# Attention probability-value sums of a step issued as two halves of 256 queries

**Profiler page.** How to read it: one execution, slowest core, us unless ns; L and a number is a source line. 1 busy time by engine, 2 the same in 40 slices (tenths; PEclk the granted TensorE clock), 3 DMA queues, 4 the chain that set the end, 5 groups by cost and what they waited for, 6 DMA issues and landing times.

```text
span 811.4 us, 12403 instructions
## 1 busy us (share of the span) xinstructions
PE 719.3 (89%) x4800; PEld 222.4 (27%) x4800; DVE 716.5 (88%) x867; ACT 609.2 (75%) x1159; POOL 96.7 (12%) x142
## 2 busy tenths in 40 slices
PE   3665999999999999999999999999999998887665
PEld 3531122222222222222222222222222222333564
DVE  6998999999998999999989999999899997741676
ACT  6562788888888788888888888888888888665044
POOL 5499600000000000000000000000000001210312
PEclk9996899999999999999999999999999999999998
DMA  3000000101010101010101010101010000000001
GB/s 113 14 2 16 11 20 8 24 4 23 4 28 0 22 7 23 4 24 4 27 1 21 8 23 4 24 4 27 1 23 4 14 1 14 1 1 1 0 1 52
DMA packets 40425, 12.26 MB, mean 15 GB/s; under 512 B 35888, under 2 KB 40112, under 8 KB 40368
## 3 DMA queue, kind: packets, MB, share of 16 engines
q1 hardware_dynamic: 40368, 11.49, 6.3%
HBM read 2.29 MB, written 1.05 MB: 4 GB/s over the span
## 4 chain that ended last, share of the span: by engine, by line
PE 70%; DVE 19%; ACT 7%; issue 2%; POOL 1%; DMA 1%; SPq 0%; DVEq 0%; ACTq 0%
PE ps L733 28%; PE ps L779 23%; PE ps L721 12%; DVE mpart L1098 11%; ACT kn_raw L552 4%; PE ps L808 2%; PE ps L645 1%; PE ps L814 1%; ACT xn L453 1%; DMA x<-x_dram 1%; DVE stats L1013 1%; PE ps L744 1%; ACT kn_raw L541 1%; DVE qn_raw L1113 0%; DVE first_raw L1128 0%
## 5 line engine op out<-in xcount | busy, mean ns | idle before, releaser
L1098 DVE TENSOR_REDUCE mpart<-ps 128x2 f32<-128x1024 f32 x512 | 601.2, 1221 | 26.3 <-PE ps L721 21.0
L552 ACT ACTIVATE kn_raw<-ps 128x512 f32<-128x512 f32 x1024 | 532.1, 603 | 122.9 <-PE ps L779 121.6
L779 PE MATMUL ps<-qb,kb 64*128 64x512 bf16 x1024 | 292.7, 385 | 12.4 <-ACT kn_raw L552 9.7
L733 PE MATMUL ps<-kn_raw,vt 128*32 128x512 f32 x2048 | 273.5, 606 | 4.2 <-ACT kn_raw L541 4.1
L721 PE MATMUL ps<-kb,qa 64*128 64x512 bf16 x1024 | 202.1, 390 | 29.3 <-DVE mpart L1098 28.7
L779 PEld LDWEIGHTS ps<-qb,kb 64*128 64x128 bf16 x1024 | 71.5, 93 | 328.0 <-ACT kn_raw L552 270.4
L721 PEld LDWEIGHTS ps<-kb,qa 64*128 64x128 bf16 x1024 | 52.0, 94 | 125.0 <-DVE mpart L1098 114.1
L342 POOL TENSOR_SCALAR ve<-mv 128x4 f32<-128x4 f32 x16 | 4.8, 300 | 657.1 <-DVE mv L1016 656.6
L733 PEld LDWEIGHTS ps<-kn_raw,vt 128*32 128x32 f32 x2048 | 40.3, 108 | 67.4 <-issue 46.6
L645 PE MATMUL ps<-kc,xn 128*128 128x128 f32 x64 | 11.3, 308 | 19.3 <-ACT xn L453 14.8
L485 ACT ACTIVATE kb<-ps 128x1024 bf16<-128x1024 bf16 x16 | 15.7, 1027 | 9.4 <-PE ps L671 9.4
(11 more groups left out here) (118 smaller groups left out, 327.7 us busy)
## 6 DMA issues: line engine op xcount, KB each, us to landing
x<-x_dram SPq DMA_DIRECT2D x4, 256.0 KB, 5.6
qb<-qn_raw SPq DMA_TRANSPOSE x64, 2.4
out_dram<-x SPq DMA_DIRECT2D x4, 256.0 KB, 2.3
qa<-qn_raw SPq DMA_TRANSPOSE x60, 2.4
w<-w_dram SPq DMA_DIRECT2D x1, 641.0 KB, 7.0
w<-w_dram SPq DMA_DIRECT2D x1, 384.0 KB, 5.0
kc<-k_dram SPq DMA_DIRECT2D x1, 192.0 KB, 2.9
```

The lines of the kernel that those rows point to most:

```text
L552: act.activation(probs[:, j % PROBS, :], ps[:, bank(key), :], ACT.Exp, scale=SCALE).then_inc(ring_used, 1)
L733: last = pe.matmul(ps[32 * h:32 * h + 32, B_OUT, :], vt[:, kt, HQ * (n % QUADS) + h, :], probs[:, j % PROBS, :], start=(kt == 0 and n % 2 ...
L779: pe.matmul(ps[:, bank(key), :], kb[rows, 2 * (n % QUADS) + h // 2, kt * P:(kt + 1) * P], qb[rows, n % 2, h // 2, :], start=True, stop=Tru ...
L1098: dve.tensor_reduce(mpart[:, n % 2, t, 2 * pr:2 * pr + 2, j], ps[:, B_PAIR + 2 * pr:B_PAIR + 2 * pr + 2, :], AX.X, ALU.max).then_inc(pair_ ...
```

**Old kernel.**

- median of 3 runs: 816.46 us (816.07 to 817.91)
- profiled execution, its own time: 813.18 us
- its span: 811.4 us
- TensorE (PE) busy: 719.3 us, 89%
- VectorE (DVE) busy: 716.5 us, 88%
- ScalarE (ACT) busy: 609.2 us, 75%
- granted TensorE clock, mean: 0.976

**Task.**

```python
x = x + _L0_attn_a_ref(_layernorm(x), qkv_w, qkv_b, proj_w, proj_b)
# inside _L0_attn_a_ref, B, N, C = 1, 2048, 128; H, D = 16, 8
attn = jnp.einsum('bhnd,bhmd->bhnm', q, k) * scale
attn = jax.nn.softmax(attn, axis=-1)
out = jnp.einsum('bhnm,bhmd->bhnd', attn, v)
```

**Change tried.** Before, a step of TensorE is: sums (512 queries, 4 heads), scores 0 and 1, the second max pair, score 2, the first max pair of the next step, score 3. After, it is: sums of queries 0 to 255, scores 0 and 1, the second max pair, sums of queries 256 to 511, scores 2 and 3, the first max pair of the next step. The step that opens the bank's accumulation and the one that closes it keep their sums in one piece, in the first place.

```diff
-            def sums(g):
+            def sums(g, half):
 
                 n, kt = divmod(g, STEPS)
-                if kt == 0 and n >= 1 and n % 2 == 0:
-                    pe.wait_ge(ot_s, n // 2)
-                pe.wait_ge(ring_used, ring(("scores", n, kt, HQ - 1)))
+                if half == 0:
+                    if kt == 0 and n >= 1 and n % 2 == 0:
+                        pe.wait_ge(ot_s, n // 2)
+                    pe.wait_ge(ring_used, ring(("scores", n, kt, HQ - 1)))
+                opens, closes = kt == 0 and n % 2 == 0, kt == STEPS - 1 and n % 2 == 1
+                if opens or closes:
+                    if half == 1:
+                        return
+                    cols = slice(0, CW)
+                else:
+                    cols = slice(half * (CW // 2), (half + 1) * (CW // 2))
                 for h in range(HQ):
                     j = g * HQ + h
-                    last = pe.matmul(ps[32 * h:32 * h + 32, B_OUT, :], vt[:, kt, HQ * (n % QUADS) + h, :],
-                                     probs[:, j % PROBS, :], start=(kt == 0 and n % 2 == 0),
-                                     stop=(kt == STEPS - 1 and n % 2 == 1))
-                last.then_inc(pv_s, 1)
+                    last = pe.matmul(ps[32 * h:32 * h + 32, B_OUT, cols], vt[:, kt, HQ * (n % QUADS) + h, :],
+                                     probs[:, j % PROBS, cols], start=opens, stop=closes)
+                if cols.stop == CW:
+                    last.then_inc(pv_s, 1)
...
                 if g >= LAG:
-                    sums(g - LAG)
+                    sums(g - LAG, 0)
                 scores(n, kt, (0, 1))
                 if ahead < UNITS * STEPS:
                     max_scores(ahead, 1)
-                scores(n, kt, (2,))
+                if g >= LAG:
+                    sums(g - LAG, 1)
+                scores(n, kt, (2, 3))
                 if ahead + 1 < UNITS * STEPS:
                     u = (ahead + 1) // STEPS
                     if (ahead + 1) % STEPS == 0:
                         pe.wait_ge(queries_s[u % 2], turned_by(u, 1))
                     max_scores(ahead + 1, 0)
-                scores(n, kt, (3,))
                 for key in beside(n, kt):
                     do_beside(key)
...
             for g in range(UNITS * STEPS - LAG, UNITS * STEPS):
-                sums(g)
+                for half in range(2):
+                    sums(g, half)
```

**Estimate beforehand.** VectorE, at 2.37 us a step, was taken to bound the steady steps, above TensorE's 2.28, so they keep their length; about half of VectorE's 21 us idle time returns: 816.5 - 10 = 807 us, range 798 to 828.

**Effect.** Change in run time: -4.9%.

The kernel takes 776.93 us (median of 4 runs, 772.94 to 777.23) where before took 816.27 us (4 runs, 813.06 to 817.91): a ratio of 0.951, 95% interval 0.947 to 0.955, or 39 us less. The direction was forecast, a quarter of the size was.

The account below looks back on a forecast made before the run.

Parts of the forecast that it names:

- The direction: Whole kernel: forecast faster by over 0.2%, chance 0.60; within 0.2%, 0.15; slower by over 0.2%, 0.25.
- The step that failed: Attention loop: VectorE, at 1.18 us a reduction and 2.37 us a step, sets the steady steps, which keep their length.
- That the last score no longer waits behind ScalarE: TensorE's step: the last score stops waiting behind ScalarE; listed among TensorE's savings, with no size of its own.
- That about half of the 21 us that VectorE waits for TensorE comes back, 10 us: VectorE's idle time in the whole kernel: about half of 21 us comes back, taken as 10 us off 816.5.
- TensorE's wait for the stored sums: Where TensorE waits for the stored sums (0.59 us), some of VectorE's idle time was to remain.
- the better fit of the transposes: Between max pairs standing 1.1 to 1.25 us apart, the 0.63 us of transposes was to fit mostly.
- That a half takes 0.58 us and a step of TensorE 2.28 us: TensorE's step: half the sums 0.58 us, the step 2 x 0.58 + 2 x 0.23 + 2 x 0.33 = 2.28 us.
- the two last scores side by side: TensorE's step: the last two scores run beside each other, listed among TensorE's savings without a size of its own.
- the 0.10 us: TensorE's step: cost of one more switch between scores and sums, by which 0.31 us exceeds 0.21.
- The strongest way to slower: 256-column sums held up by 16 weight loads and fillings: half 0.75 us, step 2.62, kernel about 830; slower overall, chance 0.25.
- uneven pairs starve VectorE: Loop before: pairs 0.44 then 1.95 us apart; work put into the long stretch starves VectorE, 21.0 us in the whole kernel.

**Why it came out faster, and by four times what was forecast.**

The main cause: with the sums whole, each steady step held a wait of about 0.18 us of TensorE for a PSUM bank of the score ring. The ring has three banks, so a step's last score needs the bank of its first, and ScalarE's exponential freed it only 1.08 us after that first score was issued. The last score so started 0.41 us behind the max pair in front of it, where 0.23 us is enough (the distance from other scores to the pair behind them, and of this score once the exponential is short). 0.31 us to the sums and 1.00 us for them followed. That made 2.39 us, on each steady step. With half of the sums between the first and the last scores, the last scores come 1.11 to 1.13 us behind the first ones, and the bank is free. TensorE's own step is then 2.21 us, VectorE's floor is 2.26 us, and steps are 2.26 us apart: 0.13 of the 0.18 us come back, and then VectorE is in the way. Two runs show it from both sides: with ScalarE's exponential halved and TensorE's order that of before, the kernel fell to 0.964 of its time (786.5 us); with the last score left in its old place, and only the sums cut in two and one half moved between the scores, it fell to 0.954 (778.6 us), the same as the whole change within the intervals (0.951). The cut without the move, both halves at the head of the step, changed nothing (817.3 us, a ratio of 1.002).

**The step that failed: VectorE was seen to reduce 13 pairs in 15.37 us, 2.37 us a step, was held to set the steady step by that, and so the steady steps were forecast to keep their length.** It took an engine's observed pace for its floor, and the steady step, forecast to stay at 2.39 us, went to 2.26. With each reduction halved and all else that of before, steady steps still started 2.39 us apart, with VectorE idle for 1.10 us of each, so it did not set them. The floor stood in a row read for the prediction: two reductions behind a wait took 2.36 us, 1.14 us apart. Elsewhere in the same trace three behind the small operations that end a unit took 3.48 us, 1.13 us apart, against 3.62 us for three in a steady stretch. The page before said it too, in its chain of work that ended last: 70% TensorE and 19% VectorE, which became 27% and 63%. Of the 0.12 us a step by which VectorE was starved, most left no idle time, because records of 1.22 us at a pace of 1.13 us overlap, and an overlap that shrinks is not called idle. The rest, about 0.03 us a step, shows only in the page's sum. The Trainium skill ("Perfetto Trace Analysis", section Optimizing Scalar/DVE Operations) says that a profiled duration is longer than the time an instruction keeps the engine, since the acknowledgement of its writes overlaps with the next one. The trace agrees: 1.22 us recorded, 1.131 us apart at the floor.

The account of the 36.0 us by which the span fell (811.4 to 775.4), by the moments at which VectorE has a unit's maxima complete. Up to the first unit's it took 72.8 us before and 75.9 after, 3.1 more. From there to the last unit's it took 605.0 and 574.4 us, 30.6 less. Behind that it took 133.6 and 125.2 us, 8.5 less. In the last part there are no max pairs and VectorE holds no score up, so the wait for the bank stands open: in the 66 and 59 us behind the last maxima, TensorE was idle ahead of scores for 9.5 us before, all of it for ScalarE's exponential, and for 0.1 us after:

```profile
L779 PE MATMUL ps<-qb,kb 64*128 64x512 bf16 x77 | 19.2, 384 | 9.5 <-ACT kn_raw L552 9.5
...
L787 PE MATMUL ps<-qb,kb 64*128 64x512 bf16 x78 | 18.8, 386 | 0.1
```

**That the last score no longer waits behind ScalarE: seen, and given no price.** It was one clause among TensorE's savings, and as VectorE was held to set the step, it was worth nothing in the sum. It was the main mechanism: 0.18 us a step, which stood in the forecast's own list as 0.41 us from the max pair to the last score beside 0.23 us from scores to a pair.

**That about half of the 21 us that VectorE waits for TensorE comes back, 10 us: the right kind, smaller.** It was 6.0 us (21.0 to 15.0). Near a unit's start 0.69 and 0.85 us of idle time became 0.55 and 0.42, and TensorE's wait for the stored sums stayed in part, as forecast (4.1 us before, 2.6 after). That the better fit of the transposes is the reason was not shown by itself. So the forecast of 807 us had the right sign from a side effect, and lacked the main one.

**That a half takes 0.58 us and a step of TensorE 2.28 us: right, or nearly.** Halves take 0.57 to 0.58 us; TensorE's own step is 2.22 us in the kernel after (399.97 to 402.19 in its trace), as the way from a pair to the sums is 0.31 us and not 0.33. The reason given for part of it was wrong, though: the two last scores side by side save no TensorE time that shows, since a lone score already ran beside a matmul of the pair. With the last score left in its old place TensorE's step was 2.21 us in the stretches that VectorE did not hold up. The Trainium skill ("TensorEngine Tiling (Array Packing)", section Tiling Modes, Key Properties) says that tiles work independently and that a change of tiling mode drains the array. The traces agree with the first: matmuls of a score and a pair start 0.01 us apart. The second fits: from a score or a pair to the sums, which use another mode, it is 0.31 us, where from a pair to a score in the same mode it is 0.21; that the 0.10 us are a drain no run shows.

**The strongest way to slower, that weight loads hold up the short products and a half takes 0.75 us: did not happen.** A half took 0.57 to 0.58 us. With both halves at the head of the step, 16 products took 1.00 to 1.01 us where 8 took 1.00. The price set on it, about 830 us, does not follow from its terms: 0.25 us on 256 steps is 64 us, and no row gives the 50 us taken off again. It was near what such a step costs, though: two orders with steps of 2.61 us took 836 and 849 us.

Whole sums did not get this gain in either of the two other orders that were run. Placed as one piece between the second pair and the last two scores, they gave 836 us, and with only the last score moved up it was 849 us: four scores still follow each other without sums in between, and the fourth waits for the first one's exponential, in a step of 2.61 us both times. One whole block in a step leaves such a run of four wherever it stands, so the cut seems needed with three banks, though by itself it did nothing; that is an argument from the order, and further places were not run.

What stays open: why the stretch up to the first unit's maxima took 3.1 us longer (its granted clock was 0.86 in the first 73 us, 0.90 before); whether the 0.3% between the whole change and the one with the last score left late is real, and why halving the exponential stopped at 786.5 us. There reductions were 1.150 us apart, not 1.131, with pairs standing as unevenly as before, which would fit the forecast's point that uneven pairs starve VectorE; that wasn't tried by itself.

**What to carry to other kernels.**

An engine that looks full may still be paced by another. Take its floor from a stretch where it has a backlog (start to start of what it does right behind a wait or a side job), not from its busy share or the pace of the steady loop, and compare: here it was 1.13 against 1.19 us. Look also at the chain of work that ended last, which named TensorE at 70% while both engines were busy for 88 and 89%. In a loop that issues in order over a ring of buffers, write for each buffer the time from the use that fills it to the use that needs it free, and put the long block of independent work inside that time; if one block can't be inside each such stretch, cut it. The gain ends at the next engine's floor.

**What the runs showed that was not expected.**

- A float32 product of 128x32 weights and 512 columns can be cut into two of 256 at no measurable cost when they follow each other (16 in 1.00 to 1.01 us, 8 in 1.00 us), and at about 0.07 us a half when other matmuls stand between (0.57 us against half of 1.00).
- A lone 64-row score shares its time with a 64-row matmul of another product: the two started 0.01 us apart, and a score, a pair and a score took 0.54 us from sums to sums.
- Halving VectorE's reduction from 1024 to 512 columns cut its record from 1.22 to 0.69 us and left the steady step as it was.
